# Rope tables in two halves, head 0 built among the rope queries, copies ahead of factors, an earlier first gate step

### Which function is being tuned?

```python
q_c = _rms_norm(x @ wq_down.T, q_norm_w)                    # rank 1536
q_nope = (q_c @ wq_up.T).reshape(bs, seq_len, NH, D_NOPE)   # 16 heads x 128
q_pe = (q_c @ wq_rope.T).reshape(bs, seq_len, NH, D_ROPE)   # 16 heads x 64
kv_c = _rms_norm(x @ wkv_down.T, kv_norm_w)                 # rank 512
kv_up = (kv_c @ wkv_up.T).reshape(bs, seq_len, NH, D_NOPE + D_V)
k_rope_shared = (x @ wk_rope.T).reshape(bs, seq_len, 1, D_ROPE)
q_pe, k_rope_shared = _apply_rope(q_pe, cos, sin), _apply_rope(k_rope_shared, cos, sin)
scores = jnp.einsum('bqhd,bkhd->bhqk', q, k) * scale        # causal mask, softmax
out = jnp.einsum('bhqk,bkhd->bqhd', probs, v).reshape(bs, seq_len, NH * D_V) @ wo.T
x = _layernorm(x + out)
topk_vals, topk_idx = jax.lax.top_k(x @ router_weight.T, 2)
comb_w = jnp.sum(jax.nn.softmax(topk_vals, axis=-1), axis=-1)
y = _mlp(x, sh_gate, sh_up, sh_down) + _mlp(x, r_gate, r_up, r_down) * comb_w[:, None]
x = _layernorm(x + y)
```

### What does the change do?

- The key tables are made in halves of 512 columns; the first waits for the positions posk alone, the second is made two steps behind each of chunks 1 to 10, with its sines at chunk 12. ident is made first.
- Head 0's keys and values are built between rope blocks 1 and 2, into W, from a weight slice loaded for it; ScalarE copies all 16 blocks. The loads of wo wait for head 0's end.
- In attention VectorE copies Pt before the factors of the tile that ended, not after.
- In the last stage ScalarE copies the transposes and leaves the normalisation of x to steps 0 to 3; the transposes use pg1 and pu1; step 0 waits for tiles 0 to 3 only and the transposes of tiles 6 and 7 stand inside it. Router logits go to a bf16 tile jk, each waiting for the one before; they begin at step 3 and end at step 31, and the routing weights are made in step (16, 1).

```diff
         step.done(vec.tensor_scalar(k_f, dst, -PI, 2 * PI, ALU.is_lt, ALU.mult))
+        yield
         vec.tensor_tensor(dst, dst, k_f, ALU.add).then_inc(s_red, 1)
+        yield
...
@@ -210,7 +227,7 @@
...
@@ -239,6 +256,8 @@
...
                      allow_small_or_imprecise_dtypes=True).then_inc(s_iota, 1)
+            gps.iota(iota_t[:], [[1, 128]], channel_multiplier=-1,
+                     allow_small_or_imprecise_dtypes=True).then_inc(s_iota, 1)
...
                               wkvh[q]).then_inc(p_wkv[q], 16)
-            gps.iota(iota_t[:], [[1, 128]], channel_multiplier=-1,
-                     allow_small_or_imprecise_dtypes=True).then_inc(s_iota, 1)
             gps.memset(ones_b[:], 1.0).then_inc(s_const, 1)
...
@@ -277,6 +294,8 @@
...
             gps.wait_ge(p_mm, 32)
+            gps.dma_start(wkg0.rearrange("p (c o) -> p c o", c=NKC),
+                          wku_r[:, :, 0:256]).then_inc(p_wkg, 16)
             load_wr(0)
...
@@ -323,6 +342,30 @@
...
                               ).then_inc(p_tr, 1)
+            def first_head():
+                ten.wait_ge(p_te, 32)
+                ten.wait_ge(p_wkg, 16)
+                for k in range(16):
+                    if k >= 2:
+                        ten.wait_ge(p_ble, k - 1)
+                    dst = ptr[k % 2]
+                    for rc in range(NKC):
+                        if k < 8:
+                            mm = ten.matmul(
+                                dst[:], wkg0[:, rc * 256:rc * 256 + 128],
+                                kvc_bf[:, rc * S + k * 512:rc * S + k * 512 + 512],
+                                start=(rc == 0), stop=(rc == NKC - 1))
+                    if k >= 8:
+                        for kc in range(4 * (k - 8), 4 * (k - 7)):
+                            for rc in range(NKC):
+                                mm = ten.matmul(
+                                    dst[:, kc % 4 * 128:kc % 4 * 128 + 128],
+                                    kvc_bf[:, rc * S + kc * 128:rc * S + kc * 128 + 128],
+                                    wkg0[:, rc * 256 + 128:rc * 256 + 256],
+                                    start=(rc == 0), stop=(rc == NKC - 1))
+                    mm.then_inc(p_bld, 1)
...
@@ -366,6 +409,8 @@
...
                 mm.then_inc(a_ru, 1)
+                if r == 1:
+                    first_head()
             for g in range(2 * NH):
...
@@ -391,16 +436,16 @@
...
-            def sines(n):
+            def sines(n, cols):
                 for k, dst in enumerate((sint, cost)):
                     sca.wait_ge(p_trd, 2 * n + k + 1)
-                    sca.activation(dst[:], dst[:], AF.Sin).then_inc(p_sin, 1)
+                    sca.activation(dst[:, cols], dst[:, cols], AF.Sin).then_inc(p_sin, 1)
...
             sca.activation(ifr[:], ifra[:], AF.Exp).then_inc(p_ifr, 1)
-            sines(0)
+            sines(0, slice(0, 512))
             sca.wait_ge(s_const, 4)
...
                     turned(c - 1)
+                if c == 12:
+                    sines(1, slice(512, 1024))
             turned(31)
-            sca.wait_ge(p_small, 64)
+            sca.wait_ge(p_small, 48)
             for g in range(2 * NRC):
...
+                        sca.activation((V0 if k >= 8 else K0)[:, o:o + 512], ptr[k % 2][:],
+                                       AF.Copy).then_inc(p_ble, 1)
...
-            def tables():
-                sincos_steps(vec, step, qpe[0][:], qpe[1][:], tD[:], tC[:],
-                             sint[:], cost[:], p_trd)
-            vec.wait_ge(s_iota, 2)
+            def tables(cc):
+                return sincos_steps(vec, step, qpe[0][:, cc], qpe[1][:, cc], tD[:, cc],
+                                    tC[:, cc], sint[:, cc], cost[:, cc], p_trd)
+            vec.wait_ge(s_iota, 3)
+            vec.tensor_scalar(ident[:], iota_t[:], 0.0, 1.0, ALU.is_equal,
+                              ALU.mult).then_inc(s_ident, 1)
             for src, fa, fb, done in ((ifq, ifa, ifb, s_freq), (ifr, ifra, ifrb, p_ifr)):
...
@@ -452,16 +507,16 @@
...
                 vec.tensor_tensor(fa[:], fa[:], fb[:], ALU.add).then_inc(done, 1)
-            vec.wait_ge(p_small, 64)
+            vec.wait_ge(p_post, 16)
             vec.wait_ge(p_ifr, 4)
...
                 ifr[:].unsqueeze(1).to_broadcast([128, 32, 32]), ALU.mult))
-            tables()
-            vec.wait_ge(s_iota, 3)
-            vec.tensor_scalar(ident[:], iota_t[:], 0.0, 1.0, ALU.is_equal,
-                              ALU.mult).then_inc(s_ident, 1)
+            for _ in tables(slice(0, 512)):
+                pass
+            second = tables(slice(512, 1024))
+            vec.wait_ge(p_small, 48)
             vec.wait_ge(p_sin, 2)
...
@@ -489,16 +544,22 @@
...
                     ALU.mult, ALU.mult).then_inc(p_nrm, 1)
+                if 1 <= c <= 10:
+                    next(second)
+                    next(second)
+                if c == 15:
+                    vec.wait_ge(p_sin, 4)
             vec.wait_ge(p_if, 64)
...
                                         ALU.add))
-            tables()
+            for _ in tables(slice(0, 1024)):
+                pass
             for tt in range(2):
...
             vec.wait_ge(a_rs, 2)
-            vec.wait_ge(p_sin, 4)
+            vec.wait_ge(p_sin, 6)
             vec.tensor_tensor(cost[:], cost[:], rsb[:], ALU.mult)
...
-        KT = [sbC(f"KT{i}", [128, S], BF16) for i in range(2)]
-        VK = [sbC(f"VK{i}", [128, S], BF16) for i in range(2)]
+        KT = [K0] + [sbC(f"KT{i}", [128, S], BF16) for i in range(2)]
+        VK = [V0] + [sbC(f"VK{i}", [128, S], BF16) for i in range(2)]
         wkg = [sbC(f"wkgC{i}", [128, NKC * 256], BF16) for i in range(2)]
+        def buf(h):
+            return 1 + h % 2 if h else 0
         qn_sl = [sbC(f"qnC{i}", [128, TOK], BF16) for i in range(2)]
...
@@ -631,28 +693,28 @@
...
             def load_wkg(h):
-                if h >= 2:
-                    gps.wait_ge(c_b, side_no[h - 2, 15] + 1) if h > 2 else gps.wait_ge(c_k0, 16)
+                if h >= 3:
+                    gps.wait_ge(c_b, side_no[h - 2, 15] + 1)
                 gps.dma_start(wkg[h % 2][:].rearrange("p (c o) -> p c o", c=NKC),
...
-            load_wkg(0)
             gps.dma_start(tri[:], trim).then_inc(c_msk, 16)
...
                 gps.dma_start(qp_sl[i][64:128, :], qpm).then_inc(c_msk, 16)
-            load_wkg(1)
-            load_wkg(2)
+            for h in range(1, 4):
+                load_wkg(h)
+            gps.wait_ge(c_pv, NG)
             for db in range(4):
...
                               wo_[db]).then_inc(t_wo[db], 16)
-            for h in range(3, NH):
+            for h in range(4, NH):
                 load_wkg(h)
...
                 w = wkg[h % 2]
-                ten.wait_ge(c_wkg[h % 2], 16 * (h // 2 + 1))
+                ten.wait_ge(c_wkg[h % 2], 16 * ((h + 1) // 2))
                 if k < 8:
...
                     keys = slice(b * 512, b * 512 + 512)
-                    ten.matmul(dst, qn_sl[h % 2][:, q], KT[h % 2][:, keys],
+                    ten.matmul(dst, qn_sl[h % 2][:, q], KT[buf(h)][:, keys],
                                start=True, stop=False)
...
@@ -733,20 +795,11 @@
...
                         Pt[n % 2][:, b * 128:b * 128 + 128],
-                        VK[h % 2][:, kc * 128:kc * 128 + 128],
+                        VK[buf(h)][:, kc * 128:kc * 128 + 128],
                         start=(g == 0 and b == 0),
...
-            for k in range(8):
-                for half in range(2):
-                    m = 2 * k + half
-                    if m >= 4:
-                        ten.wait_ge(c_v0e if half else c_k0e, k - 1)
-                    dst = pS[m // 2 % 2][:, (m % 2) * 512:(m % 2) * 512 + 512]
-                    build(0, k + 8 * half, dst).then_inc(c_k0, 1)
-            ten.wait_ge(c_k0e, 8)
-            ten.wait_ge(c_v0e, 8)
             ten.wait_ge(c_msk, 48)
...
@@ -827,6 +872,11 @@
...
                                           ALU.min).then_inc(c_top, 1)
+                if 0 <= n - 2 < NGRP:
+                    width = groups[n - 2][4]
+                    vec.wait_ge(c_t, n - 1)
+                    vec.tensor_copy(Pt[n % 2][:, 0:width],
+                                    pT[:].bitcast(BF16)[:, 0:width]).then_inc(c_te, 1)
                 if ends_tile(n - 1):
...
@@ -843,11 +893,6 @@
...
                         vec.reciprocal(fac[:, cc], ssum[:, cc]).then_inc(c_fac, 1)
-                if 0 <= n - 2 < NGRP:
-                    width = groups[n - 2][4]
-                    vec.wait_ge(c_t, n - 1)
-                    vec.tensor_copy(Pt[n % 2][:, 0:width],
-                                    pT[:].bitcast(BF16)[:, 0:width]).then_inc(c_te, 1)
                 if ends_tile(n - 3) and groups[n - 3][3] > 1:
...
         N_LG = 128
+        ROUTED = (16, 1)
         logits_after = []
         left = N_LG
-        for gi, tt in steps:
```

(65 more changed lines are left out.)

### What did one profiled run look like?

The page is one execution under the profiler, slowest core; times in us unless marked ns, Lnnn a source line. Parts: engine busy times, 40 slices in busy tenths (PEclk is TensorE's granted clock), DMA queues, the critical chain, the costliest instruction groups (busy, mean ns, idle before and its releaser), DMA issues.

```text
span 2955.0 us, 49116 instructions; the slowest of 8 cores (2944.9 to 2955.0 us)
## 1 busy us (share of the span) xinstructions
PE 2751.1 (93%) x18296; PEld 1494.5 (51%) x18296; DVE 1352.1 (46%) x2545; ACT 797.7 (27%) x1558; POOL 110.4 (4%) x211
## 2 busy tenths in 40 slices
PE   4999889989999999888899899999999999999997
PEld 3764346666666666544444344444444444444442
DVE  3342427777777777744388531121213121221216
ACT  2333006666666666512200000000000000000002
POOL 1100000000000000000000000000000000000000
PEclk9999999999999999999999999999999999999999
DMA  8654447000100000043455344434444444444412
GB/s 139 119 86 75 90 93 128 11 19 11 20 11 14 16 11 16 2 143 57 93 115 121 72 72 79 78 72 81 77 72 84 74 73 84 72 74 84 72 29 114
DMA packets 50083, 203.24 MB, mean 69 GB/s; under 512 B 5888, under 2 KB 18176, under 8 KB 33408
## 3 DMA queue, kind: packets, MB, share of 16 engines
q0 software_dynamic: 34752, 161.53, 31.5%
q1 hardware_dynamic: 15104, 38.57, 3.9%
HBM read 346.90 MB, written 14.68 MB: 122 GB/s over the span
## 4 chain that ended last, share of the span: by engine, by line
PE 76%; DVE 12%; issue 6%; ACT 4%; DMA 1%; DVEq 0%; SPq 0%; ACTq 0%; POOLq 0%
PE pg L1041 17%; PE pu L1041 17%; PE pd L1059 15%; PE pkvA L310 4%; DVE nmx L823 4%; PE pd L1020 3%; PE pBC L658 3%; PE pkvA L339 3%; PE pkvA L377 3%; PE pSC L687 2%; PE pSC L689 2%; PE pTC L720 2%; PE pOC L733 2%; ACT P L787 2%; DVE Pt L849 1%
## 5 line engine op out<-in xcount | busy, mean ns | idle before, releaser
L1041 PE MATMUL pg<-x1T,W 128*128 128x512 bf16 x2304 | 520.8, 379 | 1.5 <-ACT x1T L1075 1.5
L1041 PE MATMUL pu<-x1T,W 128*128 128x512 bf16 x2304 | 520.8, 379 | 0.0
L1059 PE MATMUL pd<-W,OH 128*128 128x512 bf16 x2304 | 502.1, 380 | 18.2 <-DVE cmb L1173 12.8
L1199 DVE TENSOR_TENSOR OH<-gs,pu 128x512 bf16<-128x512 bf16 x144 | 99.1, 688 | 761.6 <-PE pu L1041 761.6
L1095 ACT ACTIVATE gs<-pg 128x512 bf16<-128x512 f32 x144 | 86.0, 597 | 1280.3 <-PE pg L1041 1280.2
L823 DVE TENSOR_REDUCE nmx<-pSC 128x1 f32<-128x1024 f32 x320 | 355.9, 1112 | 52.4 <-PE pSC L689 29.0
L787 ACT ACTIVATE P<-pSC,nmx 128x1024 bf16<-128x1024 f32 x320 | 328.4, 1026 | 166.9 <-DVE nmx L823 166.6
L1059 PEld LDWEIGHTS pd<-W,OH 128*128 128x128 bf16 x2304 | 224.3, 98 | 294.6 <-issue 28.6
L1041 PEld LDWEIGHTS pg<-x1T,W 128*128 128x128 bf16 x2304 | 225.4, 98 | 273.2 <-issue 1.6
L1041 PEld LDWEIGHTS pu<-x1T,W 128*128 128x128 bf16 x2304 | 225.4, 98 | 271.9
L1181 DVE TENSOR_TENSOR xs<-xs,pd 128x512 f32<-128x512 f32 x256 | 176.0, 688 | 267.7 <-PE pd L1059 267.7
(11 more groups left out here) (165 smaller groups left out, 2053.8 us busy)
## 6 DMA issues: line engine op xcount, KB each, us to landing
W<-wgu POOLq DMA_DIRECT2D x72, 1024.0 KB, 8.3
W<-wdn POOLq DMA_DIRECT2D x36, 1024.0 KB, 8.3
W<-xz POOLq DMA_DIRECT2D x24, 512.0 KB, 6.6
W<-wo POOLq DMA_DIRECT2D x4, 2048.0 KB, 38.1
xs<-xr SPq DMA_DIRECT2D x8, 1024.0 KB, 14.4
stg<-rw SPq DMA_DIRECT2D x16, 512.0 KB, 4.9
out<-xs SPq DMA_DIRECT2D x8, 1024.0 KB, 3.9
W<-wqd POOLq DMA_DIRECT2D x12, 512.0 KB, 5.8
```

What stands on the lines that cost most here:

```text
L1041: mm = ten.matmul(bank[:], gu(gi)[:, o:o + 128], x1T[:, dc * TOK + tt * 512:dc * TOK + tt * 512 + 512], start=(dc == 0), stop=(dc == NDC - 1))
L1059: mm = ten.matmul(pd(n), OH[:, o:o + 128], wd(u)[:, ic * 512:ic * 512 + 512], start=(ic == 0), stop=(ic == 7))
```

### How long did it take before?

| | |
|---|---|
| time, median | 2955.81 us |
| profiled execution, its own time | 2956.07 us |
| its span | 2955.0 us |
| TensorE busy | 2751.1 us (93%) |
| VectorE busy | 1352.1 us (46%) |
| ScalarE busy | 797.7 us (27%) |
| latents of the keys, from the first matmul | about 40.5 to 184 us |
| query latents, rope queries, other queries | 184 to 274, 274 to 328, 328 to 420 us |
| attention | about 445 to 1275 us |
| output projection, norm, transposes | 1278 to 1426 us |

### Faster or slower?

Run time went down by 2.3%.

The kernel takes 2886.0 us, 69.7 us less than 2955.7; the ratio is 0.9765, 95% interval 0.9737 to 0.9794. (Some executions of both kernels were disturbed; times here are the middle of the others.) The profiled execution took 2885.73 us, its span 2884.7 us.

What follows compares the result with a forecast made beforehand. Bound by TensorE (busy 2751 of 2955 us), so gains come from its 204 idle us: 17 + 7 + 15 + 20 + 13 = 72 us, giving 2884 us, range 2862 to 2904.

Steps and rivals of the forecast that it cites:

- Start: Kernel start: tables wait for posk alone, half width, ident first; chunk 0 ends near 29 us, not 47; gain 17 us.
- Head 0's build: Moved from behind the stage boundary to between rope queries, covering rotation waits; masks and queries become exposed; net gain 7 us.
- Attention: Transposes wait 77.3 us for the copy Pt; VectorE nearly always busy in a head's last tiles, so only 15 us go.
- First gate step: 61 us stretch before the gate steps: ScalarE hands its normalisations to later steps, step 0 covers last turns; gain 20 us.
- Router: The 12.8 us wait for cmb goes, gain 13 us; logits one by one, five a step, may cost a us or two.

### Why was the prediction right, and where its reasons failed?

The forecast was 2884 us, 72 us less, from five gains; the measured time is 2886.0, 70 us less. The main cause is as forecast: TensorE is busy as long as before (2751.1 and 2752.2 us), and about 70 us of its waits went, at the start, around head 0's build, in attention, and most of all between the start of the output projection and the first down projection (34.7 us).

- **Start, forecast 17 us, measured 12.2.** The forecast let the first chunk of key latents, chunk 0, end near 29 us instead of 47, when the last kv weights have landed 26 us after their issue. Right that the wait for ident went and that the kv weights end it. The size was off: the last piece is issued at 3.9 us and lands at 30.3, and eight matmuls of chunk 0 come behind it, so chunk 0's first rotation starts at 32.6. Chunk 1 then takes 5.9 us of matmuls where it took 4.1 before, with a granted clock of 1.00 both times; why stays open. The forecast also gave a share to making the tables in halves. With the tables made whole, but still behind the small load of positions and with ident first, the kernel took the same 2886.0 us: whole tables are ready at 25.4 us, before chunk 0. So the gain is that of the two removed orders (tables behind the broadcast, ident behind the tables), until the weights take over; no run tells how much each of them gave.
- **Head 0's build, forecast 7 us, measured 7.3 net.** From the rope queries to the first scores 12.2 us went. Between the rope blocks the build took 15.1 us of matmuls (18.1 where it stood before) and covers waits for the rotation: 9.4 down to 1.0 us in the rope queries, though the same wait grew from 1.5 to 4.4 in the other queries. From stage A's last matmul to the first scores 28.5 us, build included, became 10.2, all of it the wait for mask rows that the forecast had at 5 to 7. But attention got slower by 4.9 us (3.9 by the median of the cores): with the old order of the copies put back it takes 838.0 us, against 833.1 in the kernel before. Over its first 5.4 us the granted clock is 0.50, the lower of the two levels, 1.2 GHz, so that the first 12.3 us have a mean of 0.78; before, the build in front of attention stood for that (0.51 over its first 3.1 us), and attention began at 1.00. That cost the forecast had left out.
- **Attention, forecast 15 us, measured 14.1**, by putting the copy of Pt back behind the factors (2900.1 us, wait 79.5 us instead of 56.6). The size was right and the reason wrong, so the size was luck. The forecast said that in a head's last tiles VectorE is nearly always busy, so its work is the limit and most of the wait must stay. The trace has idle time of VectorE at that very place, 0.8 us a time and 74.5 us in all, waiting for accC, a tile's first product as scaled by ScalarE; behind that wait stand the next maximum and the copy to Pt. With the sum of a tile done one group later, the same work on every engine, the kernel took 2857.2 us, 28.8 less, the wait for Pt fell from 56.6 to 31.6 us, and VectorE's wait for accC was gone. So about half of what was left was order as well: exponential, accC, sum, next maximum, next exponential make a ring over two engines, and it holds TensorE up though neither is full (VectorE is busy for 652 of attention's 824 us, ScalarE for 548). The trace of before had shown 69.7 us of such waits of VectorE, too; the forecast did not count them.
- **First gate step, forecast 20 us, measured 21.6** (25.4 before step 0, less 3.8 that step 0 got longer, 6.9 to 10.7 us, by the transposes of the last two tiles and a wait; by the medians of the cores the 25.4 are 22.3). The forecast named ScalarE's load, 34 us of 61. It is not the load: with all normalisations of x back in that loop, but behind the copies of the transposes, the kernel took 2886.9 us. With them ahead of the copies, as in the kernel before, it took 2901.6: TensorE needs the banks that the copies free, and the copies stood behind an instruction that waits for VectorE. That place is worth 15.6 us; starting step 0 on four tiles is worth 5.9 (2891.9 without it). Together 21.5.
- **Router, forecast 13 us, measured 13.1 from step 1 to the first down projection.** The wait of 12.8 us for cmb is gone; no run undoes this part alone. Making the logits one by one cost nothing: the 31 steps take 214.1 us, 6.91 each, two rows of 3.45. A further 1.7 us comes in the rest, where the first down projection starts without a pause: its 256 matmuls took 57.0 us before, the first 3.2 us of these at a granted clock of 0.50, and take 55.4 now.

The Trainium skill, "TensorE: Matmul & The Clock Gate", section "Part 1: The HAM clock gate (the "warmup" mystery)", gives the start-to-start time of 512-column matmuls as 426.7 ns with a cold array and 215.7 ns with a warm one. The trace agrees: the first four of attention start at 420.66, 421.05, 421.47 and 421.90 us, 0.39 to 0.43 apart, and 16 of a gate step take 3.45 us, 216 ns each.

Of the 4.9 us that attention lost, 1.8 are seen in the first head, behind the low clock. Another 1.7 are in the last head, where the mean granted clock was 0.92 and not 0.96, and 1.4 in the 14 heads between; whether the moved build causes these stays open.

So the sum was right partly because errors met: 5 too much at the start, against 2 too little at the first gate step and 2 behind the first down projection that were not counted.

### What carries over to other kernels?

Before calling an engine full, look for its own idle time inside the stalled stretch: a ring of waits over two engines looks like load, and a tile's sum moved behind the next group's urgent work gave 28.8 us here, with the same work. In an in-order queue, what waits for another engine belongs behind what frees a buffer: the same 16.7 us of normalisations cost 0.9 us, within the noise, behind the copies and 15.6 ahead of them. Once an early wait is removed, find what ends the next one (here weights that land at 30 us) before polishing what ran in front of it.

### What did the runs show of the hardware?

The broadcast of pos (512 KB) took 17.8 us to land where posk (16 KB), issued 1.4 us earlier on the same queue, took 1.7. After 10.2 us without a matmul the granted clock was 0.50 over the next 5.4 us, a mean of 0.78 over 12.3. After 12.8 us without one, before the first down projection of the kernel before, it was 0.50 over 3.2 us. Here the low clock stayed behind the wait when the build was moved away from it, and fell on attention instead.
